# Two expert mixtures and a recurrent stage as one program part, with openings among the last steps of the stage in front

## The diff under test

The two expert stages and the recurrent stage share one block; the barriers and semaphore resets between them go, and the second mixture counts on in the first one's semaphores. In the last quarter of the first mixture, where `ahead` has nothing left, each engine does the recurrence's opening for units 0 and 1 (`last=middle.opening`), one piece per step. The convolutions of unit 0 follow the last expert step (`first_unit`). The second mixture's preparation of its first quarter is given out over half-units (13, 1) to (15, 1) of the recurrence (`beside`), the rest of it and the recurrence's last output product stand behind the first expert step (`opened`). The expert weights n = 0 to 2 of the second mixture are split by GpSimd in half-units (12, 0) to (13, 0); those from n = 8 on wait for the end of the recurrence, as their room lies over its tiles. The PSUM banks are dealt anew: the shared convolution banks are 6 and 7 instead of 0 and 1, the product goes from bank 6 to 0, the output from 7 to 1 (bank 5 for the last one). Some small tiles of the recurrence now lie in tiles of the neighbours.

```diff
     def run(self, eng, step, ahead, behind, opened=None, last=None):
...
         for q in range(Q):
             for s in range(U):
                 step(eng, q, s)
+                if opened is not None and q == 0 and s == 0:
+                    opened()
                 if q:
                     behind(q - 1, s)
                 if q < Q - 1:
                     ahead(q + 1, s)
-        for s in range(U):
-            if s == 0:
-                step(eng, Q, 0)
-            behind(Q - 1, s)
+                elif last is not None:
+                    last(s)
+        step(eng, Q, 0)
...
-    BC, X0, Z0, X1, Z1, XT = range(6)
+    BC, X0, Z0, X1, Z1, XT, DT, CU = range(8)
+    order = [(XT, 0), (DT, 0), (XT, 1), (DT, 1), (CU, 0)] + [(part, 0) for part in (BC, X0, Z0, X1, Z1)]
...
-        return ps[:, turn[part, U] % 2, :]
+        return ps[:, 6 + turn[part, U] % 2, :]
...
+        def opening(at):          # TensorE
+            if at == 6:
+                pe.wait_ge(ex.acc_ready, 4)
+                pe.wait_ge(ex.gT_sb, 4)
+                tokens_across(0)
+            if at == 10:
+                steps_of(0, -4)
+            if at == 11:
+                tokens_across(1)
+            if at == 15:
+                steps_of(1, -2)
+        def first_unit():
+            decay_ends(0, -2)
+            conv(0, BC)
+            decays_across(0, -1)
+            for part in (X0, Z0, X1, Z1):
+                conv(0, part)
...
+        def opening(at):          # VectorE
...
+            if at == 12:
+                statistics(2)
+            if at == 14:
+                softplus(0)
+            if at == 15:
+                tokens_low(1)
+        def first_unit():
+            steps_in(1)
+            decays_split(0)
...
+        @block.tensor             # mixtures_and_recurrence
+            first.opening()
+            one.ex.run(pe, first.step, first.ahead, none, last=middle.opening)
+            middle.first_unit()
+            def beside(M, p, place):
+                if (M, p, place) == (15, 0, 0):
+                    pe.wait_ge(rec.silu_sb, 80)
+                    pe.wait_ge(rec.xh_sb, 16)
+                    second.ahead(0, 6)
+                if (M, p, place) == (15, 0, 1):
+                    second.ahead(0, 7)
+                if (M, p, place) == (15, 1, 0):
+                    second.ahead(0, 10)
+                if (M, p, place) == (15, 1, 1):
+                    second.ahead(0, 11)
...
+            def opened():
+                second.ahead(0, 14)
+                middle.output(31)
+                second.ahead(0, 15)
+            def step(pe, q, n):
+                if (q, n) == (0, 1):
+                    pe.wait_ge(rec.skip_ready, 64)
+                    pe.wait_ge(rec.x_done, 31)
+                if (q, n) == (0, 2):
+                    pe.wait_ge(rec.x_done, 32)
+                second.step(pe, q, n)
+            two.ex.run(pe, step, second.ahead, none, opened=opened)
...
+        @block.vector
+            one.ex.run(v, first.step, first.ahead, first.behind, last=middle.opening)
+            first.behind(3, 0)
+            middle.first_unit()
+            first.behind(3, 1)
+            first.behind(3, 2)
+            def beside(M, p, place):
+                if (M, p, place) == (0, 0, 0):
+                    first.behind(3, 8)
+                for s in {(13, 1, 1): [0], (14, 0, 0): [1], (14, 0, 1): [2], (14, 1, 0): [3, 4], (14, 1, 1): [5],
+                          (15, 0, 1): [7, 8], (15, 1, 0): [9], (15, 1, 1): [11], (15, 1, 2): [12, 13]}.get((M, p, place), []):
+                    second.ahead(0, s)
```

More of the change, by code:

```diff
@@ L468, in quarter @@
+        self.units = self.turn * self.UNITS
+        self.into, self.hidden = into, hidden
     def quarter(self, x, q):
@@ L478, in load @@
         mem = self.mem
[L479 removed]
+        wait(sp, self.w_split, 2 * (n - 3 + 4 * self.turn))
         sp.dma_start(mem.W1[:, n % 4, :], w1).then_inc(self.w_in[n % 4], 16)
@@ L648, in vector_step, with run @@
         last.then_inc(self.acc_done, 1)
-    def run(self, eng, step, ahead, behind):
+    def run(self, eng, step, ahead, behind, opened=None, last=None):
         Q, U = self.QUARTERS, self.UNITS
-        for s in range(U):
-            ahead(0, s)
+        if opened is None:
+            for s in range(U):
+                ahead(0, s)
         for q in range(Q):
@@ L687, in experts_after_attention, with sync, tensor, ahead @@
     mem.table_link = TableSteps(mem)
[L688 to L714, removed]
+    def sync(sp):
+        for n in range(16):
+            ex.load(sp, n, w1_of(n), w2_of(n))
+        sp.wait_ge(p_mm, 4)
+    def tensor(pe):
+        def ahead(q, s):
+            if s < 4:
+                t = 4 * q + s
+                if s == 0:
+                    wait(pe, ex.acc_ready, q)
+                for c in range(8):
+                    last = pe.matmul(ps[:, 6, s * P:(s + 1) * P], AT[:, c, t * P:(t + 1) * P], w["Wpost"][:, c, :],
+                                     start=(c == 0), stop=(c == 7))
+                if s == 3:
+                    last.then_inc(p_mm, 1)
+            if s == 8:
+                ex.pe_transposes(pe, q)
+            if s == 9:
+                pe.wait_ge(sum_sb, q + 1)
+                ex.pe_logits(pe, q)
+            if s == 12:
+                ex.pe_gates(pe, q)
+            if s == 13:
+                ex.pe_bias(pe, q)
+        def opening():
             pe.wait_ge(mem.vec_in, vec_in_n)
@@ L719, in _, with scalar, ahead, step @@
             pe.wait_ge(vec_sb, 2)
[L720 to L736, removed]
+        return Parts(opening=opening, ahead=ahead, step=ex.pe_step)
+    def scalar(a):
+        def ahead(q, s):
+            if s == 8:
+                ex.act_copies(a, q)
+            if s == 10:
+                ex.act_exp(a, q)
+            if s == 12:
+                ex.act_gates(a, q)
+            if s == 13:
+                ex.act_bias(a, q)
+        def step(a, q, n):
+            if q < 4:
+                ex.act_step(a, q, n)
+        def opening():
             for i in range(2):
@@ L825, in experts_after_mamba, with vector, ahead, behind @@
-def experts_after_mamba(nc, mem, x_all, xm, x2, w, at, w1_of, w2_of, bias_of, out, out_done):
+        return Parts(opening=opening, ahead=ahead, step=step)
+    def vector(v):
+        def ahead(q, s):
+            tok, x = ex.quarter(tokens, q), ex.quarter(x_all, q)
+            if s == 3:
+                v.wait_ge(p_mm, q + 1)
+                flat = tok.rearrange("p t d -> p (t d)")
+                v.tensor_tensor(flat, flat, ps[:, 6, :], ALU.add).then_inc(sum_sb, 1)
+                v.wait_ge(sum_sb, q + 1)
+                added.statistics(v, q, tok)
+            if s == 5:
+                added.normalise(v, q, tok, tok)
+            if s == 6:
+                v.wait_ge(x_added, q + 1)
+                into.statistics(v, q, x)
+            if s == 7:
+                into.normalise(v, q, mem.stage_a[:, q % 2, :, :], x)
+            if s == 9:
+                ex.vector_low(v, q)
+                ex.vector_centre(v, q)
+            if s == 10:
+                ex.vector_select(v, q)
+            if s == 11:
+                ex.vector_gates(v, q)
+            if q == 1 and s == 14:
+                v.wait_ge(exp_ready, 1)
+                constants(v)
+        def behind(q, s):
+            tok, x = ex.quarter(tokens, q), ex.quarter(x_all, q)
+            if s == 0:
+                v.wait_ge(ex.acc_done, 16 * q + 16)
+                after.statistics(v, q, tok)
+            if s == 1:
+                after.normalise(v, q, tok, tok)
+            if s == 2:
+                v.wait_ge(x_final, q + 1)
+                final.statistics(v, q, x)
+            if s == 8:
+                final.normalise(v, q, tok, x)
+        return Parts(ahead=ahead, behind=behind, step=ex.vector_step)
@@ new lines, in gpsimd, with add, ahead, behind @@
+    def gpsimd(g):
+        def add(norm, q, done):
+            g.wait_ge(norm.done, 4 * q + 4)
+            g.tensor_tensor(ex.quarter(x_all, q), ex.quarter(x_all, q), ex.quarter(tokens, q), ALU.add).then_inc(done, 1)
+        def ahead(q, s):
+            if s == 3:
+                added.power(g, q)
+            if s == 5:
+                add(added, q, x_added)
+            if s == 6:
+                into.power(g, q)
+                if q == 0:
+                    for n in range(3):
+                        ex.split(g, n)
+        def behind(q, s):
+            if s == 0:
+                after.power(g, q)
+            if s == 1:
+                add(after, q, x_final)
+            if s == 2:
+                final.power(g, q)
+        def step(g, q, n):
+            if q == 0 and n + 3 < 16:
+                ex.split(g, n + 3)
+            if q == 1 and n in (8, 10, 12):
+                mamba_tables(g, mem, (n - 8) // 2)
+        return Parts(ahead=ahead, behind=behind, step=step)
@@ new lines, in sync, with tensor, ahead @@
+    def sync(sp):
```

(226 more changed lines are left out.)

1279 lines of the change are left out of this document (596 added, 683 removed).

## The computation

```python
x = L0_attn_X
x = x + _layernorm(_L0_attn_ref(_layernorm(x), ...))   # attention, 16 heads
x = x + _layernorm(_L0_ffn_ref(_layernorm(x), ...))    # 16 experts, top 4, gelu, width 256
x = x + _layernorm(_L1_attn_ref(_layernorm(x), ...))   # 4 layers of the recurrence below
x = x + _layernorm(_L1_ffn_ref(_layernorm(x), ...))    # norm, mix, norm, 8 experts, top 2, silu, width 512
...
# one layer of _L1_attn_ref
xn = _layernorm(x, ln_w[i], ln_b[i])
zxbcdt = xn @ in_w
conv = conv_b + sum(xp[:, k:k + L, :] * conv_w[k] for k in range(4))   # of columns 256:640, then silu
h = h * dA_t[:, :, None, None] + dBx_t[..., None] * B_t[:, None, None, :]   # scan over 256 positions
y = jnp.einsum('bhpn,bn->bhp', h, C_t)                                  # then skip, silu(z) gate, norm
x = x + y @ out_w
...
# every expert of a mixture, for all tokens
acc = acc + (act(x @ w1e + b1e) @ w2e + b2e) * ce[:, None]
```

## Baseline

| | span or window | TensorE busy | VectorE busy | ScalarE busy | GpSimd busy | granted TensorE clock |
|---|---|---|---|---|---|---|
| whole | 1220.7 us | 1087.8 (89%) | 775.0 (63%) | 655.8 (54%) | 440.4 (36%) | |
| first experts, inside | 309 to 555 us | 236.35 | 123.76 | 98.02 | 46.20 | 0.98 |
| seam 1 | 550 to 560 us | 0.00 | 4.90 | 0.00 | 3.29 | 0.50 |
| seam 1 | 560 to 570 us | 2.98 | 3.22 | 5.88 | 8.10 | 0.50 |
| seam 1 | 570 to 580 us | 7.50 | 2.18 | 2.39 | 4.29 | 0.65 |
| recurrence, inside | 600 to 940 us | 329.06 | 283.28 | 231.53 | 162.96 | 0.99 |
| seam 2 | 950 to 960 us | 2.42 | 2.75 | 0.63 | 2.44 | 0.62 |
| seam 2 | 960 to 970 us | 0.23 | 5.91 | 0.00 | 3.50 | 0.50 |
| seam 2 | 970 to 980 us | 3.35 | 4.38 | 0.78 | 4.67 | 0.50 |
| seam 2 | 980 to 990 us | 4.47 | 5.16 | 2.25 | 2.69 | 0.50 |
| second experts, inside | 1000 to 1215 us | 210.01 | 123.23 | 96.56 | 38.52 | 1.00 |

### One profiled run, no edit

The page is one execution under the profiler, slowest core; times in us unless marked ns, Lnnn a source line. Parts: engine busy times, 40 slices in busy tenths (PEclk is TensorE's granted clock), DMA queues, the critical chain, the costliest instruction groups (busy, mean ns, idle before and its releaser), DMA issues. The chain is left out here.

```text
span 1220.7 us, 22542 instructions
## 1 busy us (share of the span) xinstructions
PE 1087.8 (89%) x7970; PEld 924.2 (76%) x7970; DVE 775.0 (63%) x2291; ACT 655.8 (54%) x1294; POOL 440.4 (36%) x484
## 2 busy tenths in 40 slices
PE   4899999993999999983899999999998279999996
PEld 3677777763899999982778878878886269999996
DVE  4677777753265646443688888888887446666544
ACT  3677777770343535432767667667673034454542
POOL 4455555553131510105463563563523234112001
PEclk9899999997899999995999999999998569999999
DMA  3200000003010000001000000000000111000000
GB/s 84 68 2 0 0 0 0 0 2 94 4 42 1 1 1 2 1 1 52 1 1 27 1 1 27 1 2 1 1 2 1 35 52 53 1 10 1 10 1 18
DMA packets 23626, 18.36 MB, mean 15 GB/s; under 512 B 3400, under 2 KB 22384, under 8 KB 23536
## 3 DMA queue, kind: packets, MB, share of 16 engines
q1 hardware_dynamic: 23536, 17.19, 4.9%
HBM read 16.13 MB, written 1.05 MB: 14 GB/s over the span
## 5 line engine op out<-in xcount | busy, mean ns | idle before, releaser
L645 DVE SCALAR_TENSOR_TENSOR tokens_a<-ps,gates,tokens_a 128x128 f32<-128x128 f32 x512 | 144.2, 345 | 214.5 <-PE ps L541 211.8
L438 POOL TENSOR_TENSOR norm<-norm,neg_half 128x4 f32<-128x4 f32 x36 | 36.6, 1016 | 360.3 <-DVE norm L434 360.3
L289 POOL TENSOR_TENSOR probs<-probs,rden 128x1024 f32<-128x1024 f32 x64 | 121.2, 1893 | 119.0 <-DVE rden L264 119.0
L571 ACT ACTIVATE tokens_b<-ps,cols 128x512 f32<-128x512 f32 x128 | 81.0, 683 | 124.8 <-PE ps L533 124.8
L571 ACT ACTIVATE f_hidden<-ps,cols 128x512 f32<-128x512 f32 x128 | 80.9, 683 | 101.5 <-PE ps L533 101.5
L541 PEld LDWEIGHTS ps<-f_W,f_hidden 128*128 128x128 f32 x1024 | 124.3, 192 | 5.2
L541 PEld LDWEIGHTS ps<-e_W,tokens_b 128*128 128x128 f32 x1024 | 124.0, 192 | 5.0
L541 PE MATMUL ps<-f_W,f_hidden 128*128 128x128 f32 x1024 | 124.5, 275 | 0.0
L541 PE MATMUL ps<-e_W,tokens_b 128*128 128x128 f32 x1024 | 124.4, 275 | 0.0
L219 ACT ACTIVATE probs<-ps,nm 128x256 f32<-128x256 f32 x256 | 118.2, 481 | 10.1 <-DVE nm L258 10.1
L258 DVE TENSOR_REDUCE nm<-ps 128x4 f32<-128x1024 f32 x64 | 78.4, 1224 | 33.6 <-PE ps L174 33.6
(11 more groups left out here) (249 smaller groups left out, 2666.8 us busy)
## 6 DMA issues: line engine op xcount, KB each, us to landing
e_W<-in_L_ffn_w_dram SPq DMA_DIRECT2D x32, 128.0 KB, 2.4
f_W<-in_L_ffn_w_dram SPq DMA_DIRECT2D x32, 128.0 KB, 2.3
m_cw<-in_L_attn_conv_w_dram SPq DMA_DIRECT2D x4, 768.0 KB, 4.1
in_all<-in_L_attn_in_w_dram SPq DMA_DIRECT2D x1, 1288.0 KB, 7.0
x_all<-in_L_attn_X_dram SPq DMA_DIRECT2D x4, 256.0 KB, 4.1
out_dram<-x_all SPq DMA_DIRECT2D x4, 256.0 KB, 2.3
probs<-in_L_attn_Wq_dram SPq DMA_DIRECT2D x1, 512.0 KB, 5.4
Wpost<-in_L_attn_Wpost_dram SPq DMA_DIRECT2D x4, 128.0 KB, 5.4
```

The lines of the kernel that those rows point to most:

```text
L289: g.tensor_tensor(slot, slot, rden[:, j1 % 4, :].rearrange("p (w o) -> p w o", o=1).broadcast_to([P, W, 256]), ALU.mult).then_inc(s["n_rea ...
L571: last = a.activation(self.mem.hidden[:, k % 2, h, :], self.H[:, k % 2, h, :], self.func, bias=self.bias_of(n, h))
L645: last = v.scalar_tensor_tensor(out=acc[:, t, :], in0=self.Y[:, j % 2, t * P:(t + 1) * P], scalar=self.gates(of)[:, t, gate:gate + 1], in1 ...
```

## Forecast, written ahead of the run

TensorE was taken to bound the three stages, with time lost mainly at the two seams between them. Gains of 27 + 26 = 53 us gave 1171 us, range 1159 to 1185.

## On the chip

New time over old: 0.958, so faster.

The changed kernel took 1172.94 us (median of four runs, 1170.97 to 1174.26) against 1224.07 us before: a ratio of 0.958, 95% interval 0.957 to 0.960, 51 us less.

The account below looks back on a forecast made before the run.

Parts of the forecast that it names:

- Seam 1: Between last expert product and first recurrent step: about 18 us instead of 45, so 27 us gained.
- The slow first expert steps: Start of the second experts: final output product and gates stand among the first expert steps, costing about 8 us.
- The work beside the last half-units: Last five recurrent half-units: some 16 us more VectorE work where it is 83% busy, charged 6 us.
- the second seam: Last recurrent to first expert product: of the 43 us gap, 29 us gained, about 26 if routing is late.
- a late chain of routing: At the recurrence-to-second-experts gap: routing finishing late would cut the gain from 29 to about 26 us.
- The way in which it could have ended slower: Inserted waits stopping TensorE in order for more than both gaps' 88 us; about 1230 us then expected; slower: chance 0.02.

## Review

### Why the prediction was right, and which of its terms were not

**The main cause.** The kernel is 51 us faster because the openings of two stages now run beside work that TensorE is busy with, in place of two gaps of 44 and 43 us in which it mostly waited (seam 1 between the first experts and the recurrence, seam 2 between the recurrence and the second experts). Undoing only the first placement, in the same merged block, cost 23.7 us (1196.60 us); undoing only the second cost 22.1 us (1195.06 us); undoing both left 7.7 us of gain to the merged block itself (1215.51 us against 1223.20). The rival, that the gain comes from the barriers, resets and loads that the merge does away with, explains those 7.7 us and no more. How much of the rest comes from the higher clock at the first seam was not separated.

**Seam 1, forecast 27 us, was right in its steps.** The forecast was 18 us in place of 45, of which 10 us are the convolutions of the first unit, 3 us small products moved into the last expert quarter, and 4 us a wait for a VectorE step behind the last accumulation and its statistics; these add up to 17, not 18. Measured: 13.2 us from the last expert products to the first recurrent step, of which 10.3 us are the convolutions and 2.5 us a wait for exactly that VectorE step, and 2.8 us more in the experts, where TensorE was busy 2.7 us longer: 28.5 us gained in the traces. The run with only this placement undone gives 23.7 us, since without it the merged block already saves some 4 us here. That the other engines' share of the opening is free under the experts, which the forecast left unpriced, held: VectorE took on 8.0 us of work there.

**The slow first expert steps, forecast 8 us, were right.** The first expert product follows the recurrence at once, but the gates (the weights with which each token's chosen experts count) and the last output product stand behind it; from the first expert product to the end the kernel takes 237.5 us instead of 229.6, 7.9 us more; with the second opening put back it takes 229.3 us again.

**The work beside the last half-units, forecast 6 us, was mis-sized: 12.6 us.** This is the step that failed. The forecast charged some 16 us of VectorE work with 6, as VectorE was busy for only 83% inside the recurrence; so it counted on the idle share to take up the rest. In the traces the idle share took up almost nothing: from the start of half-unit (14, 0) to the last recurrent product VectorE was busy for 30.5 us of 40.8 before and for 43.4 us of 52.9 after. 12.9 us of work went in, and the stretch grew by 12.1 us. With half of the norms' work left out, VectorE had 4.9 us less to do and the stretch was 4.1 us shorter, while TensorE's busy time in it stayed the same (40.8 and 40.9 us). That the other 8 us of added work cost as much is read from the totals and not shown by a run. Moving the same work to another place in VectorE's queue, or moving the transposes that wait for it on TensorE, shortened the stretch by 1.5 us and 0.5 us and did not make the kernel faster (1175.23 and 1173.48 us). What the idle time consists of is in the waits: before the change VectorE's waits in this stretch were 3.3 us for GpSimd's root, 3.2 us for TensorE's product and 1.6 us for ScalarE's exponential, and these engines in turn waited for VectorE (GpSimd's root 8.5 us, ScalarE's exponential 3.5 us). After it the same 3.3 us for the root are still there; the 3.2 us for the product are gone, 0.5 us are left for the exponential, and others of 0.4 to 1.9 us have come, some of them inside the added work. So the sum of the idle time stayed and its parts did not; why the sum stayed is not shown. The Trainium skill, "DVE: scalar operands, raw-bit mode, write accounting and state across instructions", section 5, says that VectorE's queue is one in-order queue; the traces agree, as work placed between the scan and the weights of half-unit (14, 1) held the weights up (scan at 898.23, weights at 905.07). VectorE is not the whole account either: half-unit (14, 1) took 6.5 us of work and grew by 6.1 us, but the last half-unit took 4.5 us and grew by 6.0, and its last 8.3 us are TensorE products without a wait, at a granted clock of 0.50.

**What balanced it.** For the second seam the forecast was 26 us, and the traces give 22.1 (42.6 - 12.6 - 7.9). The term above was 6.6 us too small, but the forecast had kept back 3 us for a late chain of routing, which then paid for something else. Seam 1 gave 1.5 us more than forecast, and a slower start ahead of both seams took 1.9 us, so the traces give 48.7 us for the forecast 53; the medians are 51 us apart, because the profiled execution before the change lay 1.6 us below its median and the one after it 0.8 us above. So that 1171 us lies within 2 us of the measured 1172.94 is in part luck.

**The way in which it could have ended slower** was waits in program order that cost more than both gaps, 88 us. They cost 12.6 us beside the last half-units and 7.9 us among the second experts.

**The clock.** In most of the gaps before the change the granted clock was 0.50, that is 1.2 GHz, with TensorE busy for 0.00 to 4.47 us of 10 us; inside the stages it was 0.98 to 1.00, 2.4 GHz. After the change it stayed at 1.00 through seam 1 (545 to 575 us, TensorE busy for 7.48 to 9.87 us of 10). At seam 2 it fell, after a wait of 5.6 us, to 0.50 from 925 to 935 us and 0.67 from 935 to 945 us, where the first expert products take 0.63 us in place of 0.39; from 955 to 965 us, after 10 us without idle time, it was 1.00 again. The Trainium skill, "TensorE: Matmul & The Clock Gate", Part 1, "What's actually happening", gives the same two levels and says that activity releases the throttle; the rows agree. What of the 12.6 and 7.9 us is due to the clock was not separated. With the second mixture's norms moved behind the decay weights in one half-unit, the first expert products did run at full speed (0.39 us), and the kernel was no faster (1175.23 us): TensorE then waited 4.95 us for the gates.

### What to carry to other kernels

When two stages are bound by the same engine and the gap between them is a chain of small steps on the others, place the chain beside the last steps in front: each of two such gaps of over 40 us gave some 22 to 24 us here, while merging the blocks alone gave 7.7. What added work costs depends on which engine the stretch waits for. Beside the first experts, where TensorE was busy for all but 0.1 us, 8.0 us of VectorE work cost nothing beyond TensorE's own 2.7 us. Beside the last half-units, where the engines wait for each other in a chain, 12.9 us of VectorE work at a busy share of 75% cost 12.1 us. So charge added work in such a chain in full, and not net of the engine's idle share. If an engine's idle time in a stretch stays the same when its work there is added to or halved, look for the bound of that stretch on this engine first, even though another engine is the bound of the kernel.

### What was not expected of the hardware

A run of 64 products at the head of the first experts, which the change does not move, took 9.00 us after the change and 7.41 us before, with granted clocks of 0.88 and 1.00 in the same window. In the profiles of all six variants of the changed kernel, too, it took 8.92 to 9.04 us; the kernel before has one profile. Why the clock was lower there, and whether the change has a part in it, is open.
